# A transformer layer on eight cores: where GpSimd's side work, the row-sum broadcasts and the last expert sums stand in their engines' order

## What was changed

GpSimd's side work that stood behind the masks of a pair's last group stands behind the masks of the next pair's first group, ahead of that group's own; the load of the next query weights moves likewise. `close` for the group before is issued behind the row sums of unit 1 instead of unit 4. In the tail the sums of tiles 0 to 6 follow gate-up blocks 6, 7, 9, 10, 12, 13 and 15 (counted from 0) instead of every second block from block 1 on, and tile 7 follows the first tile of the down projection.

```diff
+        def portions(q):
+            if q % NQB == NQB - 1:
+                return []
+            if q % NQB == 0 and q:
+                return [q - 1, q]
+            return [q]
+
         for q in range(NGRP):
...
                 g.tensor_tensor(own, own, by, ALU.mult).then_inc(s_msk, 1)
-            if 2 <= q < NQT + 2:
-                scatter(q - 2)
-            if q < 2 * NE:
-                round_weights(q)
-            elif q < 2 * NE + 6:
-                round_shared(q - 2 * NE)
-            if q % NQB == NQB - 1 and QFRONT <= q // NQB + 1 < 7:
+            for k in portions(q):
+                if 2 <= k < NQT + 2:
+                    scatter(k - 2)
+                if k < 2 * NE:
+                    round_weights(k)
+                elif k < 2 * NE + 6:
+                    round_shared(k - 2 * NE)
+            if q % NQB == 0 and QFRONT < q // NQB + 1 <= 7:
                 g.wait_ge(s_qmm, q_blocks_through(q))
-                load_query_weights(q // NQB + 2)
+                load_query_weights(q // NQB + 1)
...
-                    if q >= 1 and u == 4:
+                    if q >= 1 and u == 1:
                         close(q - 1)
...
         tail = [(tb, ic) for tb in range(NCHO // 2, NCHO) for ic in range(8)]
+        sums_behind = {6: 0, 7: 1, 9: 2, 10: 3, 12: 4, 13: 5, 15: 6}
         for n, (tb, ic) in enumerate(tail):
             shared_hidden(tb, ic)
-            if n % 2 == 1 and n // 2 < HT:
-                choices(n // 2)
+            if n in sums_behind:
+                choices(sums_behind[n])
         for tt in range(HT, NQT):
             shared_last(tt)
-            if tt > HT:
+            if tt - 1 >= HT:
                 v.wait_ge(s_shd, 2 * tt)
-                choices(tt - 1)
+            choices(tt - 1)
         v.wait_ge(s_shd, 2 * NQT)
         choices(NQT - 1)
```

## The program it belongs to

```python
xn = layernorm(x)                                   # x: 2 x 8192 x 1024
# causal attention, 16 heads of 64
scores = q @ k.T / sqrt(64); scores = where(causal, scores, -inf)
attn = softmax(scores) @ v @ Wo + bo
# mixture of 8 experts, 2 per token, and one shared expert
topw, topi = top_k(sigmoid(xn @ gate_w.T), 2)       # topw normalised
out = sum over e: where(token chose e, mlp_e(xn) * mean weight of e, 0)
out = out + mlp_shared(xn)                          # mlp = silu(x@g.T) * (x@u.T) @ d.T
y = x + attn + out
```

## Where the time went without the edit

| | us |
|---|---|
| median of 3 runs | 2155.1 (2150.05 to 2293.29) |
| profiled execution | 2154.94 |
| its span, slowest core | 2153.1 (all cores 2138.7 to 2153.1) |
| TensorE matmul busy | 1995.4 (93%) |
| ScalarE busy | 1348.3 (63%) |
| VectorE busy | 626.8 (29%) |
| GpSimd busy | 292.1 (14%) |
| granted TensorE clock, mean of the slowest core | 0.982 |

### One profiled run, no edit

How to read it: one execution, slowest core, us unless ns; L and a number is a source line. 1 busy time by engine, 2 the same in 40 slices (tenths; PEclk the granted TensorE clock), 3 DMA queues, 4 the chain that set the end, 5 groups by cost and what they waited for, 6 DMA issues and landing times.

```text
span 2153.1 us, 32992 instructions; the slowest of 8 cores (2138.7 to 2153.1 us)
## 1 busy us (share of the span) xinstructions
PE 1995.4 (93%) x13792; PEld 825.7 (38%) x13792; DVE 626.8 (29%) x676; ACT 1348.3 (63%) x1571; POOL 292.1 (14%) x529
## 2 busy tenths in 40 slices
PE   5999999999988898898989999999998999999987
PEld 2444444444422222222222222222223565666533
DVE  3553544535531210212211121121103222222247
ACT  3555555555389899998989999999990011112110
POOL 2000000000011221113121020111001011111032
PEclk9999999999999999999999999999999999999999
DMA  9876667665394583947738385541206796563686
GB/s 145 174 169 153 140 156 155 146 151 118 95 207 68 100 144 53 184 69 150 125 69 166 85 169 138 135 118 51 59 1 214 244 308 221 196 225 118 236 282 244
DMA packets 145075, 322.08 MB, mean 150 GB/s; under 512 B 63968, under 2 KB 96736, under 8 KB 133088
## 3 DMA queue, kind: packets, MB, share of 16 engines
q0 software_dynamic: 23328, 126.93, 32.2%
q1 hardware_dynamic: 121600, 193.04, 29.1%
HBM read 315.67 MB, written 141.03 MB: 212 GB/s over the span
## 4 chain that ended last, share of the span: by engine, by line
PE 59%; ACT 23%; issue 8%; DMA 7%; DVE 3%; POOL 0%; SPq 0%; ACTq 0%; PEldq 0%; POOLq 0%; PEld 0%; DVEq 0%
ACT qw L1146 19%; PE psK L727 10%; PE psS L828 8%; PE psV L739 6%; PE psO L848 6%; PE psGx L967 4%; PE psD L995 4%; PE psUx L967 4%; PE psL L863 3%; ACT x L1057 2%; PE psGx L1007 2%; PE psUx L1007 2%; PE psD L1018 2%; PE psX L875 2%; DMA xch<-x_b 1%
## 5 line engine op out<-in xcount | busy, mean ns | idle before, releaser
L1146 ACT ACTIVATE qw<-psS 128x1024 bf16<-128x1024 f32 (+1 forms) x1056 | 968.8, 1100 | 52.3 <-PE psS L828 48.4
L828 PE MATMUL psS<-qw,kring 64*128 64x512 bf16 (+15 forms) x2560 | 416.3, 349 | 73.0 <-ACT qw L1146 65.5
L848 PE MATMUL psO<-qw,vring 128*64 128x512 bf16 (+15 forms) x2560 | 338.1, 354 | 16.6 <-DVE cw L1418 11.5
L1156 ACT ACTIVATE sg<-psGx 128x512 bf16<-128x512 f32 x78 | 46.6, 597 | 355.1 <-PE psUx L967 250.7
L828 PEld LDWEIGHTS psS<-qw,kring 64*128 64x128 bf16 x2560 | 106.5, 93 | 422.8 <-ACT qw L1146 352.5
L580 POOL TENSOR_TENSOR qw<-qw,msk_sb 128x128 bf16<-128x128 bf16 (+1 forms) x288 | 114.4, 400 | 879.3 <-ACT qw L1146 816.3
L727 PE MATMUL psK<-xnp,wk_sb 128*128 128x512 bf16 x1008 | 230.0, 382 | 1.5 <-ACT kev L1077 1.5
L863 PE MATMUL psL<-qw,ones_blk 128*32 128x512 bf16 (+12 forms) x2560 | 227.8, 351 | 0.0
L739 PE MATMUL psV<-wv_sb,xnp 128*128 128x512 bf16 x1024 | 226.7, 379 | 1.0
L1077 ACT CAST kev<-psK 128x512 bf16<-128x512 f32 x128 | 74.7, 585 | 140.7 <-PE psK L727 135.4
L848 PEld LDWEIGHTS psO<-qw,vring 128*64 128x64 bf16 x2560 | 97.6, 108 | 159.5 <-issue 112.6
(11 more groups left out here) (211 smaller groups left out, 1579.1 us busy)
## 6 DMA issues: line engine op xcount, KB each, us to landing
ys<-ysb SPq DMA_DIRECT2D x46, 512.0 KB, 6.4
qw<-x_o POOLq DMA_DIRECT2D x16, 1024.0 KB, 10.9
k_spill<-kev SPq DMA_DIRECT2D x32, 512.0 KB, 4.4
v_spill<-vev SPq DMA_DIRECT2D x32, 512.0 KB, 6.9
wgu_d<-wexp POOLq DMA_DIRECT2D x16, 1024.0 KB
xch<-x_b POOLq DMA_DIRECT2D x15, 1024.0 KB, 11.1
kring<-k_spill SPq DMA_DIRECT2D x7, 2048.0 KB, 21.1
vring<-v_spill SPq DMA_DIRECT2D x7, 2048.0 KB, 33.7
```

The source lines that it names most:

```text
L828: ins = t.matmul(psS[n % 2][:, h * 512 + c0: h * 512 + c0 + 512 - q0], kring[rb][h * 64:h * 64 + 64, kt * 128:kt * 128 + 128], q_sb[h * 64 ...
L848: t.matmul(psO[q % 2][h * 64:h * 64 + 64, q0:512], vring[rb][:, kt * 128 + h * 64: kt * 128 + h * 64 + 64], pt[n % NPT][:, h * 512 + c0: h ...
L1146: a.activation(bass.AP(qw, 8 * T + (n % NPT) * 1024, [[QW, 128], [512, 2], [1, wide]]), bass.AP(psS[n % 2], 0, [[1024, 128], [512, 2], [1, ...
```

## Expected

The prediction took ScalarE's exponentials to set the pace in attention, TensorE in the tail. Masks -4, row sums -10, other broadcasts +3 and tail -9 gave -20 us from about 2153: 2133 us, 2120 to 2147 in 8 of 10 cases.

## Timing with the edit

Change in run time: -1.3%.

The kernel takes 2124.2 us (median of 4 runs, 2119.5 to 2130.7) against 2152.7 us before; the ratio is 0.987, with a 95% interval of 0.9834 to 0.9906. Some runs fall into a slower state, in which the cores of a die have a lower clock (2293.3 us before is one), and the medians here and in the experiments leave those runs out. The change takes off about 28 us, inside the range and 8 us more than the sum of the terms. The profiled execution took 2123.3 us; its cores span 2103.5 to 2121.5 us.

A forecast was written before the change was run, and what follows sets the result against it.

The forecast's parts named there:

- the masks at 1 us per start: Attention, pair starts: four late masks back to back cost ScalarE an estimated 1 us; four starts, about -4 us.
- The broadcast and the context bank: Attention, second group of seven pairs: broadcasting three units sooner covers the 1.64 us bank wait; 7 x 1.49, about -10 us.
- broadcasts that stand closer to the other groups' starts: Attention, other groups: the fp32 broadcast falls right behind the wait for the row sums' copy; +3 us for all.
- The tail: After the expert blocks: sums wait until gathered rows have landed, -11 us; 2 us taken back; -9 us.
- one more sum behind the gate-up blocks: Tail's end, which hangs on the last gathers: one more sum falls behind the gate-up blocks, taking back 2 us.

## Afterwards

### Why the prediction was right, and which terms of it were too small

**The main cause.** The change made the kernel about 28 us faster (ratio 0.987) because three waits were shortened. TensorE no longer waits for late masks at the starts of the second to fifth head pairs, nor at seven starts for the context bank (the buffer that collects a group's context); in the tail it no longer waits for a sum that needs rows not yet gathered. With GpSimd's side work alone moved, attention became 10.1 us shorter, with the earlier broadcast alone 9.3 us, and with the later sums alone the tail 9.9 us; together they gave 21.2 and 9.8 us (medians of eight cores). So the parts nearly add up.

**Direction, size and range held, in part by luck.** The forecast was 2133 us, between 2120 and 2147; it came to 2124.2 us. Two terms were too small, and a loss that was not forecast, 5.6 us for a late load of query weights, took part of the difference back. With that loss put right the kernel took 2119.8 us, just below the range.

**The step that failed: the masks at 1 us per start.** The prediction took the late masks to cost ScalarE 1 us at a pair's start, 4 us in all. When GpSimd's side work alone was moved, attention gained 10.1 us, and at the fourth pair's start of one core ScalarE's gaps fell from 7.77 to 3.98 us. The miss has two parts. The wait itself was priced too low: at the 8 of 32 starts (four pairs on eight cores) where the granted clock stayed at 1.00, late masks cost ScalarE 1.6 to 1.9 us. And the forecast had nothing for what came behind the wait: at the other 24 starts the clock fell, and they cost 2.6 to 4.3 us. At the start named above, TensorE paused for 1.97 us at the first mask, and its granted clock then stood at 0.50 for the 6 us that followed. At that clock it was slower than ScalarE: it was busy throughout, ScalarE idled about 0.5 us at each of the next three steps, and the broadcast came late as well. The trace of the change has 1.00 throughout at the same place. The Trainium skill, "TensorE: Matmul & The Clock Gate", section "HAM oscillation — how this bites in real kernels", describes a matmul loop in which a wait for DMA puts the array back to its slow clock every time that it returns. The traces here agree in kind, with a wait for a mask: a pause of 1.97 us stands ahead of the 0.50.

**The broadcast and the context bank: right in kind, a little too small.** The prediction had seven waits of 1.64 us for the context bank, which a broadcast three units sooner would cover. All seven (11.5 us) are gone. It priced each at the 1.49 us that ScalarE idled directly behind it. Here too the clock fell at some starts: with the side work alone moved, TensorE's wait of 1.64 us at the fourth pair's start of that core was followed by a granted clock of 0.50 (from 984 to 986 us), and ScalarE idled another 1.47 us. The forecast allowed 3 us for broadcasts that stand closer to the other groups' starts. There ScalarE's gaps in a pair's three long groups, on the slowest cores, were typically 0.26 + 0.68 + 0.36 us and are now 0.68 + 0.36 + 0.68: 0.42 us more per pair, 3.4 us over eight pairs. The net forecast, 7 us, compares with 9.3 us measured with the broadcast alone (some 13 us on the four cores that had no other stall).

**The tail: right.** The stall went, and the tail became 9.8 us shorter. The forecast of 9 us was 11 for the stall and the slow matmuls behind it, less 2 for one more sum behind the gate-up blocks. On the median core, the stretch from the last expert down product to the last gate-up product fell from 67.2 to 55.2 us, and the down products behind it grew from 31.0 to 33.2. The waits for the last gathers stayed about as long: 1.76 and 1.78 us on the slowest core before, 1.37, 1.57 and 0.17 us on the slowest after.

**Not forecast: the query weights.** The prediction had not counted the load of query weights, which the change moves behind a nine-unit group and two portions of side work. It came late on every core, and TensorE waited 1.0 to 6.0 us in all for it. Issued ahead of the side work, it came in time and attention shortened by 5.6 us more (996.8 to 991.2 us). So the change's own order gave that much back. The first of these loads landed 29.7 to 33.7 us after its issue behind the side work, against 9.1 to 15.6 us ahead of it. The Trainium skill, "DMA: Bandwidth & Descriptors", section "Two DMAs through the same engine are not ordered", says that descriptors in one queue of one DMA engine start in order; these landing times agree.

**What stays open.** In four of the six kernels that were profiled, the one before among them, one to four cores show a stall in the sixth pair (TensorE 4.0 to 17.1 us, ScalarE 4.8 to 17.9) without a releaser in the profile. Nine of nine end within 5 us of a late 16 KB packet on the DMA queue that the profile calls instruction, so TensorE probably waited for instructions; that was not tested, and why the packet was late is open. Because the metric is the slowest core, such a stall can hide part of a gain: with the broadcast alone moved, the core with the stall of 17.9 us was the slowest.

### What to carry to other kernels

When an engine that is not the bottleneck shares a queue between short urgent work and long deferrable work, put the deferrable part where the next urgent work is farthest away, and check every load that moves with it for the lead that it loses. Price a short TensorE stall by more than its length: read the granted clock of the microseconds behind it, and ask whether TensorE at half clock is still faster than the engine that it feeds. A buffer freed late by a chain (sum, broadcast, reciprocal, product) is missed first where the group in between is short: here only behind the groups of nine units.

### What the runs showed of the hardware

- A TensorE pause of 1.97 us, with TensorE busy for 1.83 of 4 us around it, was followed by 6 us at 0.50 of the clock. A pause of 1.64 us for the context bank was followed by 2 us at 0.50 with the side work alone moved. Late masks at 32 pair starts cost ScalarE 1.6 to 1.9 us where the clock stayed at 1.00 and 2.6 to 4.3 us where it fell. The 9.65 us pause in the tail before was followed by a mean granted clock of 0.57 over 5 us.
- The 256 KB load of query weights took 31.7 us behind side work in the same queue, and 14.9 us on the same core ahead of it.
- Nine TensorE stalls without a releaser each end 2.2 to 4.9 us after the start of a 16 KB packet on the instruction queue, and around each such a packet came 25.7 to 40.6 us after the one before; on cores without a stall the longest distance in attention is 25.9 us.
- With the query load issued ahead of the side work, the stall of 14.3 us on core 1 fell into one DMA transpose that took 66.6 us to land, where the median of this transpose is 4.6 us on that core. Whether one causes the other was not tested.
